# A recommendation tower in float32: the one-hot lookups regrouped from two tables by 256 samples to one table by 512

**Profiler page.** The page is one execution under the profiler, slowest core; times in us unless marked ns, Lnnn a source line. Parts: engine busy times, 40 slices in busy tenths (PEclk is TensorE's granted clock), DMA queues, the critical chain, the costliest instruction groups (busy, mean ns, idle before and its releaser), DMA issues.

```text
span 371.9 us, 13580 instructions
## 1 busy us (share of the span) xinstructions
PE 343.9 (92%) x6176; PEld 315.4 (85%) x6176; DVE 170.3 (46%) x380; ACT 184.4 (50%) x235; POOL 258.9 (70%) x265
## 2 busy tenths in 40 slices
PE   0999786989997999999999999999999999999997
PEld 0788686978787988999899999899898998999897
DVE  4589762543434435356245635355334634450220
ACT  3587251846244543473726643374635835266533
POOL 6688777777777777777777777777777777774000
PEclk9999999999996999999999999999999999999999
DMA  7957851212612125322261225321262222221000
GB/s 234 364 173 253 246 189 55 65 51 59 208 51 68 52 55 141 117 67 58 54 206 53 63 54 146 119 68 51 53 212 53 65 52 66 53 51 44 19 4 3
DMA packets 15917, 37.14 MB, mean 100 GB/s; under 512 B 5141, under 2 KB 7829, under 8 KB 15860
## 3 DMA queue, kind: packets, MB, share of 16 engines
q0 software_dynamic: 8192, 16.79, 16.9%
q1 hardware_dynamic: 7668, 19.48, 16.1%
HBM read 36.24 MB, written 0.01 MB: 97 GB/s over the span
## 4 chain that ended last, share of the span: by engine, by line
PE 71%; POOL 12%; issue 6%; DMA 4%; DVE 4%; ACT 2%; SPq 1%
PE ps_lk L509 31%; POOL rows L242 12%; PE ps_gram L536 10%; PE ps_tr L521 6%; PE ps_zt L562 6%; PE ps_mlp L562 6%; DMA ids<-in_ids_onehot 3%; PE ps_mlp L569 3%; PE ps_zt L569 3%; DVE onehot L279 2%; PE ps_mlp L577 2%; DVE table L304 2%; PE ps_lk L590 1%; PE ps_zt L549 1%; DMA rows<-in_tbl,gather_ids 1%
## 5 line engine op out<-in xcount | busy, mean ns | idle before, releaser
L242 POOL DMA_INDIRECT rows<-in_tbl,gather_ids x256 | 257.6, 1006 | 80.7 <-issue 76.2
L279 DVE TENSOR_SCALAR onehot<-ids_from 128x512 fp32r<-128x512 f32 x320 | 126.5, 446 | 93.9 <-PE ps_lk L509 68.4
L509 PE MATMUL ps_lk<-onehot,table 128*128 128x256 f32 x1248 | 161.6, 288 | 2.9 <-DVE onehot L279 2.1
L509 PEld LDWEIGHTS ps_lk<-onehot,table 128*128 128x128 f32 x1248 | 154.6, 194 | 4.1 <-issue 2.8
L360 ACT COPY xt<-ps_tr 128x512 f32<-128x512 f32 x64 | 76.8, 1200 | 91.7 <-PE ps_tr L521 89.9
L536 PEld LDWEIGHTS ps_gram<-xt 128*26 128x26 f32 x4096 | 43.9, 103 | 22.3 <-issue 19.3
L536 PE MATMUL ps_gram<-xt 128*26 128x26 f32 x4096 | 52.3, 192 | 8.7 <-issue 4.0
L287 DVE STREAM_TRANSPOSE zs<-ps_gram 128x832 f32<-128x832 f32 x16 | 16.8, 1050 | 85.6 <-PE ps_gram L536 85.6
L350 ACT COPY xt<-ps_lk 128x512 f32<-128x512 f32 x40 | 48.7, 1229 | 14.4 <-PE ps_gram L536 10.8
L521 PE MATMUL ps_tr<-ident,rows 128*128 128x128 f32 x256 | 39.3, 276 | 5.1 <-DMA rows<-in_tbl,gather_ids 3.2
L521 PEld LDWEIGHTS ps_tr<-ident,rows 128*128 128x128 f32 x256 | 29.5, 140 | 9.4 <-issue 4.1
(11 more groups left out here) (57 smaller groups left out, 153.3 us busy)
## 6 DMA issues: line engine op xcount, KB each, us to landing
ids<-in_ids_onehot SPq DMA_DIRECT2D x8, 768.0 KB
rows<-in_tbl,gather_ids POOLq DMA_INDIRECT x256
w<-in_tbl SPq DMA_DIRECT2D x8, 512.0 KB, 4.4
ids<-in_ids_onehot SPq DMA_DIRECT2D x7, 512.0 KB, 5.3
dense_x<-in_dense SPq DMA_DIRECT2D x8, 128.0 KB
zt<-in_dense SPq DMA_DIRECT2D x8, 128.0 KB
ids<-in_ids_onehot SPq DMA_DIRECT2D x2, 256.0 KB, 4.7
h<-in_tbl SPq DMA_DIRECT2D x1, 512.0 KB, 6.1
```

The lines of the kernel that those rows point to most:

```text
L242: pool.indirect_dma_start(rows[n % ROW_BUFS][:, r, :], None, t_[f"tbl_{GATHERED[r]}"], bass.IndirectOffsetOnAxis(ap=gather_ids[:, n, r:r + ...
L279: nc.vector.tensor_scalar(onehot[:, u % RING, :, :], ids_from[:, 2 * i:2 * i + 2, :], float(k), None, ALU.is_equal).then_inc(s_unit, 1)
L509: m = nc.tensor.matmul(bank(c, i)[:, j, :], table[:, 2 * i + j, part, k, :], onehot[:, u % RING, j, :], start=(k == 0 and j == 0 and part ...
```

**Timings so far.**

| what | before |
|---|---|
| time, median of three runs | 374.72 us |
| time of the profiled execution, its span | 373.96 us, 371.9 us |
| TensorE matmuls busy | 343.9 us (92%) |
| GpSimd busy | 258.9 us (70%) |
| ScalarE busy | 184.4 us (50%) |
| VectorE busy | 170.3 us (46%) |
| lookup matmuls, `ps_lk` L509 | 1248 instructions, 161.6 us |

**Reference program.**

```python
# ids (2048, 26); 26 tables of 1000 to 125000 rows x 128, float32; r_dense_x (2048, 128)
e = jnp.stack([tbl_0[ids[:, 0]], ..., tbl_25[ids[:, 25]]], axis=1)       # (2048, 26, 128)
combined = jnp.concatenate([e, r_dense_x[:, None, :]], axis=1)           # (2048, 27, 128)
z = jnp.einsum('bfd,bgd->bfg', combined, combined)[:, triu_i, triu_j]    # 351 pairs per sample
h = jnp.concatenate([z, r_dense_x], axis=1)                              # (2048, 479)
h = jnp.maximum(h @ W_top1 + b_top1, 0.0)                                # 512
h = jnp.maximum(h @ W_top2 + b_top2, 0.0)                                # 256
y = h @ W_top3                                                           # (2048, 1)
```

**Change tried.** The chunks become 2, 4, 4, 4 and 2 tiles. In the chunks of four tiles a lookup step takes one table for 512 samples, in the others still two tables for 256; there are 40 steps as before. VectorE compares the int32 ids with a column of row numbers per partition, and the pass of ScalarE that made shifted float32 ids is dropped; ids come in 40 loads through four buffers. The gathered rows have two buffers instead of three, and each half tile of gathers waits for a step named in a list (`released`). The order of the work on TensorE is written anew for a chunk of four tiles, and in the last chunk the first tile goes through layers one and two before the products of the second. There were three PSUM banks for lookups before and there are three after.

```diff
-CT = 2
-CHUNKS = TILES // CT
-CS = CT * P
...
+WIDE = (2, 4, 4, 4, 2)
+CHUNKS = len(WIDE)
+FROM = [sum(WIDE[:k]) for k in range(CHUNKS + 1)]
+XT = max(WIDE)
+assert FROM[-1] == TILES
+
+N = XT * P
+STEPS = [(k, i) for k in range(CHUNKS) for i in range(NO * WIDE[k] // XT)]
+STEP0 = [STEPS.index((k, 0)) for k in range(CHUNKS)] + [len(STEPS)]
...
-ROW_BUFS = 3
+ROW_BUFS = 2
...
 PARTS = 2
 
-LEAD = (0, 2, 8, 14, 20)
-
 SPLIT = list(range(2, NO)) + [0, 1]
...
+def released():
+
+
+
+    use, half = "use", "half"
+    r = [(use, 0), (use, 2), (use, 8), (use, 14), (use, 20), (half, 1), (use, 28)]
+    for k in range(1, CHUNKS):
+        a, e = FROM[k], STEP0[k]
+        per = KT // USE
+        if k > 1:
+            r.append((half, (a - 1) * PARTS + 1))
+        r.append((use, (e + 4) * per))
+        if k + 1 < CHUNKS:
+            r += [(use, (e + 6) * per), (use, (e + 8) * per), (use, (e + 10) * per), (half, (a + 1) * PARTS + 1),
+                  (half, (a + 2) * PARTS + 1), (half, (a + 2) * PARTS + 2)]
+    assert len(r) == TILES * 2
+    return r
...
+            def load_ids(e):
+                if e >= IDS:
+                    sp.wait_ge(s_unit, (e - IDS + 1) * KT)
                     sp.sem_inc(s_carrier["sp"], 1)
...
+                sp.dma_start(ids[e % IDS][:, :], t_["ids_onehot"][e:e + 1, :].to_broadcast([P, N])
+                             ).then_inc(s_ids[e % IDS], 16)
...
-            for n in range(TILES):
-                for h in range(2):
-                    b = n * PARTS + h
-                    if 0 < b < len(LEAD):
-                        pool.wait_ge(s_unit_used, LEAD[b])
-                    elif b >= len(LEAD):
-
-                        pool.wait_ge(s_gpart, max(b - 2 * PARTS, 0) + 1)
-                    gather(n, 2 * h)
-                    gather(n, 2 * h + 1)
+            for b, (what, count) in enumerate(released()):
+                if count > 0:
+                    pool.wait_ge(s_unit_used if what == "use" else s_gpart, count)
+                gather(b // 2, 2 * (b % 2))
+                gather(b // 2, 2 * (b % 2) + 1)
...
-            def make_units(c, lo, hi):
-                for u in range(lo, hi):
-                    i, k = divmod(u, KT)
-                    if k == 0 and c == 0 and i < 2:
-                        dve.wait_ge((s_from_a, s_from)[i], 1)
-                    elif k == 0 and 2 * i in CUT:
-                        dve.wait_ge(s_from, c * 2 + (CUT.index(2 * i) + 1))
-                    if u % USE == 0 and c * UNITS + u >= RING:
-                        dve.wait_ge(s_unit_used, (c * UNITS + u - RING) // USE + 1)
-                    nc.vector.tensor_scalar(onehot[:, u % RING, :, :], ids_from[:, 2 * i:2 * i + 2, :],
...
+            def make_units(e):
+                dve.wait_ge(s_ids[e % IDS], (e // IDS + 1) * 16)
+                for k in range(KT):
+                    if k % USE == 0 and e > 0:
+                        dve.wait_ge(s_unit_used, ((e - 1) * KT + k) // USE + 1)
+                    nc.vector.tensor_scalar(onehot[:, k, :], ids[e % IDS][:, :], own[:, k:k + 1], None, ALU.is_equal
+                                            ).then_inc(s_unit, 1)
...
-            def shift_ids(c, h):
-                act.wait_ge(s_ids[h], (c + 1) * 16)
-                if c > 0:
-                    act.wait_ge(s_unit, (c - 1) * UNITS + CUT[h + 1] // 2 * KT)
-                nc.scalar.activation(ids_from[:, CUT[h]:CUT[h + 1], :], ids[h][:, :, :], ACT.Identity,
-                                     bias=first[:, :]).then_inc(s_from, 1)
-
-            def evac_pair(c, i):
-                act.wait_ge(s_unit_used, (c * UNITS + (i + 1) * KT) // USE)
-                nc.scalar.copy(xt[:, :, NG + 1 + 2 * i:NG + 3 + 2 * i].rearrange("p s f -> p f s"), bank(c, i)[:, :, :]
-                               ).then_inc(s_lk, 1)
...
+            def evac(e):
+                k, i = STEPS[e]
+                act.wait_ge(s_unit_used, (e + 1) * KT // USE)
+                if WIDE[k] == XT:
+                    nc.scalar.copy(xt[:, :, NG + 1 + i], ps_lk[e % LB][:, :]).then_inc(s_lk, 1)
+                else:
+                    nc.scalar.copy(xt[:, 0:CS, NG + 1 + 2 * i:NG + 3 + 2 * i].rearrange("p s f -> p f s"),
+                                   ps_lk[e % LB][:, :].rearrange("p (f s) -> p f s", f=2)).then_inc(s_lk, 1)
...
+            def lookup(e):
+                c, i = STEPS[e]
+                if e >= LB:
+                    pe.wait_ge(s_lk, e - LB + 1)
+                if e <= STEP0[1]:
 
                     pe.wait_ge(s_low, 2 * i if i > 0 else NO)
                 for k in range(KT):
-                    u = i * KT + k
                     if c == 0:
-                        pe.wait_ge(s_unit, u + 1)
+                        pe.wait_ge(s_unit, e * KT + k + 1)
...
+                    if WIDE[c] == XT:
                         for part in range(2):
-
-                            m = nc.tensor.matmul(bank(c, i)[:, j, :], table[:, 2 * i + j, part, k, :],
-                                                 onehot[:, u % RING, j, :], start=(k == 0 and j == 0 and part == 0),
-                                                 stop=(k == KT - 1 and part == 1), skip_group_check=True)
+                            m = nc.tensor.matmul(ps_lk[e % LB][:, :], table[:, i, part, k, :], onehot[:, k, :],
+                                                 start=(k == 0 and part == 0), stop=(k == KT - 1 and part == 1))
+                    else:
+                        for j in range(2):
+                            for part in range(2):
+                                m = nc.tensor.matmul(ps_lk[e % LB][:, j * CS:(j + 1) * CS], table[:, 2 * i + j, part, k, :],
...
+            for k in range(1, CHUNKS - 1):
+                a, e, f, m = FROM[k], STEP0[k], STEP0[k + 1], FROM[k] // CT
+                if k > 1:
+                    turn(a, 2)
+                turn_pairs(a - 2)
+                if m > 1:
+                    layer3(m - 2)
+                lookup(e + 3)
+                if k > 1:
+                    turn(a, 3)
+                turn_pairs(a - 1)
+                if k == 1:
+                    turn(a, 0)
+                    turn(a, 1)
+                lookup(e + 4)
+                if k == 1:
+                    turn(a, 2)
+                    turn(a, 3)
                     pe.wait_ge(s_cols, 16)
                     pe.wait_ge(s_w, 16 * 4)
-                layer1(c - 1, 0)
-                if c == 1:
-                    turn(c, 0, 3)
-                gram(c, 0, 0)
-                if c + 1 < CHUNKS:
-                    lookup(c + 1, 0)
-                turn(c, 1, 0)
-                layer1(c - 1, 1)
-                turn(c, 1, 1)
-                layer1(c - 1, 2)
-                gram(c, 0, 1)
-                turn(c, 1, 2)
-                layer1(c - 1, 3)
-                turn(c, 1, 3)
-                if c + 1 < CHUNKS:
-                    lookup(c + 1, 1)
-                layer2(c - 1, 0)
-                gram(c, 1, 0)
-                if c + 1 < CHUNKS:
-                    turn(c + 1, 0, 0)
-                    lookup(c + 1, 2)
-                    turn(c + 1, 0, 1)
-                layer2(c - 1, 1)
-                if c + 1 < CHUNKS:
-                    turn(c + 1, 0, 2)
-                gram(c, 1, 1)
-
-            c = CHUNKS - 1
-            turn_pairs(c, 0)
-            layer3(c - 1)
-            last1(0, 0)
-            last1(0, 1)
-            turn_pairs(c, 1)
-            last1(0, 2)
-            last1(0, 3)
+                layer1(m - 1, 0)
+                lookup(e + 5)
+                if k > 1:
+                    turn(a + 1, 0)
+                layer1(m - 1, 1)
+                lookup(e + 6)
+                turn(a + 1, 0 if k == 1 else 1)
+                lookup(e + 7)
+                if k == 1:
+                    turn(a + 1, 1)
+                layer1(m - 1, 2)
+                lookup(e + 8)
+                turn(a + 1, 2)
+                lookup(e + 9)
+                turn(a + 1, 3)
+                layer1(m - 1, 3)
+                gram(a, 0)
+                layer2(m - 1, 0)
+                turn(a + 2, 0)
+                gram(a, 1)
+                layer2(m - 1, 1)
+                turn(a + 2, 1)
+                gram(a + 1, 0)
+                turn_pairs(a)
+                gram(a + 1, 1)
+                lookup(f)
+                turn_pairs(a + 1)
+                turn(a + 2, 2)
+                layer3(m - 1)
+                layer1(m, 0)
+                turn(a + 2, 3)
+                layer1(m, 1)
+                gram(a + 2, 0)
+                lookup(f + 1)
+                layer1(m, 2)
+                turn(a + 3, 0)
+                gram(a + 2, 1)
+                layer1(m, 3)
+                turn(a + 3, 1)
+                lookup(f + 2)
+                turn(a + 3, 2)
+                layer2(m, 0)
+                turn(a + 3, 3)
+                layer2(m, 1)
+                turn(a + 4, 0)
+                gram(a + 3, 0)
```

(274 more changed lines are left out.)

254 lines of the change are left out of this document (84 added, 170 removed).

**Forecast.** Two queues were taken to run at nearly the same rate, TensorE 84 us and GpSimd 80 us for four tiles. 374.7 - 5 - 1.6 - 6 + 1 = 363, lowered to 361 us by walking through the order; range 353 to 368.

**Effect.** New time over old: 1.104, so slower.

The changed kernel takes 415.06 us (median of ten runs, 410.57 to 420.14) against 374.67 us before (371.83 to 375.89): a ratio of 1.104, with a 95% interval of 1.099 to 1.110. It is slower by about 40 us where 361 us had been forecast.

What follows compares the result with a forecast made beforehand.

Steps and rivals of the forecast that it cites:

- Wide lookups save about 5 us: TensorE, chunks of four tiles: 16 matmuls of 512 columns replace 32 of 256 per lookup, saving 3 to 6 us, taken as 5.
- The comparison of integers costs VectorE the same: VectorE's one-hot comparisons: they stay 320 of 512 elements, and integer input was expected to cost about the same.
- Without ScalarE's pass over the ids the first lookup starts 1.6 us earlier: Ahead of the first lookup: dropping ScalarE's shift of the ids saves about 1.6 us, and matters only there.
- Early lookups fill 6 us of idle time at the front: TensorE ahead of 116 us: ten wide lookups needing no gathered row come early and fill idle time, saving 6 us.
- The new end costs 1 us: Reordered end: last rows may come later, but a pack and a transpose stand between the two last tiles, plus 1 us.
- two row buffers with named gates: Wide chunks: gathers wait for named TensorE steps, 3 us gaps raise POOL's 80 us to 92, time 385 us; chance 11%.
- the walk through the new order: Whole kernel: the new order walked through with the durations before ended a little below 363 us, so 361 was forecast.

**Why the prediction was wrong.**

The main cause, the largest of four, is that TensorE ran out of instructions: it made 18 to 20 of the measured 40 us, about half, not the whole. TensorE's instructions arrive in packets of 16 KB, one for some 127 matmuls with their weight loads, never closer than 3.38 us apart in this trace. The products of one tile are 256 very short matmuls in two halves, two packets' worth, that run in 2.4 us where nothing stops. The kernel before put a half product about every 10 us. The new order of a four-tile chunk runs seven lookups with hardly an instruction in them (16 matmuls in 3.66 us) and only then its eight half products, in the second such chunk the first four at 211.4, 215.6, 219.9 and 222.1 us. Over the whole kernel TensorE stopped in its products for 21.9 us without a releaser instead of 4.0, and of these 20.2 and 1.2 us ended 1.2 to 1.6 us past the landing of a packet. After some of the stops the granted clock fell to the lower of its two levels (1.2 GHz) for a part of the next lookup, which took 5.31 us behind a stop of 1.52 us and 6.00 us behind one of 1.54 us instead of 3.66; behind stops of 2.15 and 2.20 us it did not (3.80 and 3.86 us). What the clock cost in all, no run shows apart.

With the products of two samples put into one matmul, half as many for the same columns (every second sample then gets its products with its neighbour), the waits without a releaser fell to 1.3 us; by the ratios the changed kernel came down by 25 us and the kernel before by 7, so they came 18 us closer. With the other three causes (an operand of VectorE's comparisons, VectorE's order at the front, the order of the end) undone together, 15 us stayed, with 20.1 us of the waits; with the 5 us that the wide lookups save (512 columns instead of 256) it is 20. Undone alone, each of these three left 19.1 to 20.1 us of the waits. The 18 to 20 us are an estimate from these runs. That it is the bunched order, and not the lookups of 512 columns, that lets the instructions run out, is read from the traces: no run kept the wide lookups and spread the products.

The Trainium skill, page "Runtime: NRT & Kernel Launch", section "Instruction fetch mechanics", says that engines are refilled in blocks of 16 KiB, and calls the cost of crossing such a block "mostly hidden". The packets of 16 KB agree; hidden the cost is not here, with 20.2 us of stops behind packets.

Point by point:

- *Wide lookups save about 5 us.* Right: 3.84 - 3.66 = 0.18 us for each of 30, 5.4 us at full clock. The wide chunks had little more to give: with the products paired, the same twelve tiles took 260 us in both kernels, with waits for gathered rows, against 263.9 before.
- *The comparison of integers costs VectorE the same.* The integers do, but the change also replaced the constant by a column of row numbers. That made a comparison 500 ns instead of 446 and the mean gather 1068 ns instead of 1006; one gather at the front took 5.93 us, until VectorE's run of comparisons had ended, and TensorE stood for 5.8 us. With a constant put back alone (the lookups are then those of other rows), the kernel took 403.66 us, 10 us less by the ratios to the kernel before. The Trainium skill, page "SBUF — State Buffer", section "SBUF: two separate sides", says that GpSimd cannot write the descriptors of its DMAs while VectorE runs in a mode that uses the port both share. The gather of 5.93 us agrees with it: it ended at 30.81 us, 0.1 us behind a run of comparisons. Why a column of numbers holds a gather longer than a constant stays open, and no run here shows the port itself.
- *Without ScalarE's pass over the ids the first lookup starts 1.6 us earlier.* It started 1.1 us earlier, at 7.31 instead of 8.42 us.
- *Early lookups fill 6 us of idle time at the front, where TensorE waits for rows.* The idle time was not that: of the 3.25 us between 50 and 70 us before the change, 2.5 us were two waits in the products, one behind a copy of ScalarE and one behind a packet, and none a wait for rows. Nor was it filled: the lookup that started at 66.11 us started at 80.75. Besides the late gathers and the first stops, VectorE made the one-hot matrices of two of these lookups only after packing a tile; with VectorE's order as before alone, the kernel took 408.00 us, about 5 us less (2 to 7), which overlaps with the gain of the constant.
- *The new end costs 1 us.* It costs more than ten times that. With the old end put back alone the kernel took 400.07 us, 14 us less by the ratios, and the last stretch 43.3 us instead of 53.2. The last tile's products, packing, transpose and both layers stand in one chain after the change, with stops between them and the clock down. What it was to hide, a wait for the last rows, wasn't there: the last gather ended at 375.2 us, the last rows were turned from 389.7 us on.
- *The strongest way to the other side was two row buffers with named gates.* The sign was this rival's, the mechanism was not. GpSimd did stand at gates, once for 6.31 us, but TensorE waited for rows only once, for 5.8 us, at the front where no gate was the reason. With the products paired it waited for rows 16.3 us in the changed kernel with its two buffers, and 15.4 us in the kernel before with three.
- The step that failed is the walk through the new order "with these durations". It gave the products the time that they had 10 us apart, and every engine full clock, so it put waits for instructions at nothing; they were 20.2 us. The trace before held a small hint: one wait of 1.18 us in the products, 1.4 us behind a packet.

The parts add up: the constant, VectorE's order and the old end gave 10, 5 and 14 us alone, which makes 29; together they gave 24 (by ratios 1.104 - 1.041), since they overlap, and 15 stay.

**What to carry to other kernels.**

When an order is rewritten, count instructions per microsecond and not only busy time: a stretch of very short matmuls needs long ones between them to let its instructions arrive, as with half products 10 us apart here, and larger chunks take that cover away where they bring the short ones together. A wait marked without a releaser in the middle of a run of equal instructions is worth following to the packets of the instruction queue. A chain at the end of a kernel that leaves TensorE waiting can be paid twice, once for the wait and once for the clock, as the 24 matmuls here that took 4.70 us instead of 2.84.

**What the hardware showed that was not expected.**

- In twelve stops at the products TensorE started again only 1.23 to 1.56 us after a packet of its instructions had landed. Packets never started closer than 3.38 us in the changed kernel (3.59 before), and the 128 short matmuls of a half product, one packet's worth, run in 1.20 us.
- A comparison with a per-partition operand took 500 ns on average against 447 with a constant (128 x 512, int32 to fp32r), and the mean of all 256 gathers was 1068 against 1005 ns. The int32 input cost nothing.
- Behind stops of 1.52 and 1.54 us the granted clock was at its lower level (1.2 GHz) for a part of the next lookup: its 16 matmuls of 512 columns took 5.31 and 6.00 us instead of 3.66. Behind stops of 2.15 and 2.20 us they took 3.80 and 3.86 us.
